# Graph attention and MoE FFN on one core: in the first step, VectorE's maxima of tile 2 moved behind tile 1's tail and the weight low parts, and TensorE's expert pairs taken term by term

**Profiler page.** How to read it: one execution, slowest core, us unless ns; L and a number is a source line. 1 busy time by engine, 2 the same in 40 slices (tenths; PEclk the granted TensorE clock), 3 DMA queues, 4 the chain that set the end, 5 groups by cost and what they waited for, 6 DMA issues and landing times.

```text
span 360.8 us, 7625 instructions
## 1 busy us (share of the span) xinstructions
PE 337.7 (94%) x2925; PEld 235.2 (65%) x2925; DVE 287.5 (80%) x744; ACT 208.2 (58%) x393; POOL 137.8 (38%) x132
## 2 busy tenths in 40 slices
PE   8799969896299999999999999999999999999996
PEld 3354535782159669679579589588488497597563
DVE  5977787999948968978979879779779779685564
ACT  3579986698039448457467377287287286361130
POOL 5663342531116336336236246156056146152120
PEclk9769996998889999999999999999999999999999
DMA  7982933260003002002002002002002000000000
GB/s 224 276 232 102 211 79 116 63 187 3 0 2 90 0 16 78 0 16 76 0 17 76 0 16 77 1 16 76 0 19 68 0 16 2 0 19 2 0 16 13
DMA packets 10393, 19.90 MB, mean 55 GB/s; under 512 B 1973, under 2 KB 7333, under 8 KB 10357
## 3 DMA queue, kind: packets, MB, share of 16 engines
q1 hardware_dynamic: 10356, 19.41, 19.0%
HBM read 18.01 MB, written 1.39 MB: 54 GB/s over the span
## 4 chain that ended last, share of the span: by engine, by line
PE 78%; DVE 12%; ACT 4%; issue 3%; POOL 1%; DMA 1%; DVEq 0%
PE psum L1321 14%; PE psum L1357 10%; PE psum L1358 10%; PE psum L1361 10%; PE psum L1285 6%; PE psum L1280 6%; PE psum L1281 6%; PE psum L1268 3%; DVE ew L810 3%; PE psum L1223 2%; PE psum L1342 1%; PE psum L1339 1%; PE psum L1338 1%; PE psum L1250 1%; PE psum L1299 1%
## 5 line engine op out<-in xcount | busy, mean ns | idle before, releaser
L530 POOL TENSOR_TENSOR work<-work 128x992 f16<-128x992 f32 (+3 forms) x33 | 71.6, 2169 | 51.8 <-ACT work L643 51.8
L1357 PE MATMUL psum<-ew,h_hi 128*128 128x512 f16 x176 | 68.2, 387 | 9.6 <-DVE ew L810 9.6
L1358 PE MATMUL psum<-ew,h_hi 128*128 128x512 f16 x176 | 68.2, 388 | 0.0
L1321 PE MATMUL psum<-flat_hi,in_hi 128*128 128x124 f16 (+1 forms) x352 | 57.9, 217 | 0.2 <-POOL flat_lo L534 0.2
L1321 PE MATMUL psum<-flat_hi,in_lo 128*128 128x124 f16 (+1 forms) x352 | 57.9, 217 | 0.0
L1321 PE MATMUL psum<-flat_lo,in_hi 128*128 128x124 f16 (+1 forms) x352 | 57.9, 217 | 0.0
L1280 PE MATMUL psum<-v_hi,work 128*128 128x257 f16 x242 | 56.0, 277 | 0.2 <-ACT work L643 0.2
L1281 PE MATMUL psum<-v_lo,work 128*128 128x256 f16 x242 | 55.9, 276 | 0.0
L1048 DVE SCALAR_TENSOR_TENSOR acc_o<-psum,comb,acc_o 128x256 f32<-128x256 f32 x43 | 20.8, 483 | 32.5 <-PE psum L1361 32.2
L1361 PE MATMUL psum<-ew,h_lo 128*128 128x512 f16 x176 | 46.5, 388 | 0.0
L539 POOL TENSOR_TENSOR h_lo<-hid,h_hi 128x496 f16<-128x496 f32 (+1 forms) x22 | 30.0, 1362 | 36.7 <-ACT h_hi L672 36.7
(11 more groups left out here) (187 smaller groups left out, 661.3 us busy)
## 6 DMA issues: line engine op xcount, KB each, us to landing
adj_sb<-adj SPq DMA_DIRECT2D x11, 592.4 KB
stage<-ex_out SPq DMA_DIRECT2D x8, 512.0 KB, 3.7
out<-acc_o SPq DMA_DIRECT2D x11, 112.0 KB
xall<-x SPq DMA_DIRECT2D x1, 1120.0 KB
xall<-x SPq DMA_DIRECT2D x2, 512.0 KB, 5.0
stage<-sh_in SPq DMA_DIRECT2D x2, 512.0 KB, 10.5
stage<-ex_in SPq DMA_DIRECT2D x2, 512.0 KB, 11.9
adj_sb<-adj SPq DMA_DIRECT2D x10, 63.5 KB
```

The costliest lines, as they stand in the source:

```text
L530: nc.gpsimd.tensor_tensor(scored(p_lo[:, u], t, u), scored(prob[:, u % 2], t, u), scored(p_hi[:, u], t, u), ALU.subtract).then_inc(plo_don ...
L1321: ins = mm(bank[:, c * P:c * P + rows(t)], lhsT=a[:, w, k, cols], rhs=b[:, k, 0:rows(t)], start=(n == 0), stop=(n == len(terms) - 1))
L1357: mm(bank, lhsT=h_hi[:, 1, k, :], rhs=ew[:, 0, k, cols], start=(k == 0), stop=False)
L1358: mm(bank, lhsT=h_hi[:, 1, k, :], rhs=ew[:, 1, k, cols], start=False, stop=False)
```

**Timings so far.**

- time, median of 3 runs: 361.03 us (360.97 to 362.32)
- profiled execution, own time: 362.54 us
- its span in the profile: 360.8 us
- busy: PE / DVE / ACT / POOL: 337.7 / 287.5 / 208.2 / 137.8 us
- chain that ended last: PE / DVE / ACT: 78% / 12% / 4%

**Computes.**

```python
x = x + gnn(layernorm(x), adj, W, a, wtrans)      # x: 1354 x 256
x = x + ffn(layernorm(x), ...)

def gnn(inp, adj, W, a, wtrans):
    h = inp @ W
    e = leaky_relu(h @ a[:F] + (h @ a[F:]).T, 0.2)
    att = softmax(where(adj > 0, e, -1e12), axis=1)
    neg = -softmax(where(adj > 0, -e, -1e12), axis=1)
    return elu(concatenate([att @ inp, neg @ inp], axis=1) @ wtrans)

def ffn(x, ...):                                  # 8 experts, 2 groups of 4, top 2
    flat = layernorm(x) * ln_scale + ln_bias
    out_shared = swiglu(flat @ shared_in_w.T) @ shared_out_w.T + shared_out_b
    comb, cnt = route(flat)                       # weight of each expert for each row
    h_expert = swiglu(flat @ expert_in_w.T)       # 512 wide, one for all experts
    routed = cnt @ expert_out_bias
    for e in range(8):
        routed = routed + comb[:, e:e+1] * (h_expert @ expert_out_weight[e].T)
    return out_shared + routed
```

**Modification.** On VectorE, `prepare_start`, both `prepare_max` and `prepare_shift` of tile 2 move from between the weight low parts to behind `tail_end(1)`; `add_shared(0)` and `tail_start(1)` come directly behind low part 9, and low parts 10 to 13 keep their order but stand closer together. On ScalarE, `elu_part(1)` moves ahead of the ramps of tile 2. On TensorE, pairs 0 and 1 start on weight high parts alone and are taken by term: highs of both, h lows of both, weight lows of both; pair 2 follows in the same order of terms, waiting for each low part by itself; `mrow_part(2)` comes last, behind pair 2. No instruction is added or removed other than waits.

```diff
@@ scalar, first_tile
                 weight_hi(13)
+                elu_part(1)
                 ramps(2)
                 mrow_copy(2)
-                elu_part(1)
@@ vector, first_tile
                 weight_lo(9)
+                add_shared(0)
+                tail_start(1)
+                weight_lo(10)
+                weight_lo(11)
+                add_pair(0, 0)
+                weight_lo(12)
+                weight_lo(13)
+                tail_middle(1)
+                add_pair(0, 1)
+                tail_end(1)
                 prepare_start(2)
                 prepare_max(2, 0)
-                weight_lo(10)
                 prepare_max(2, 1)
                 prepare_shift(2)
-                add_shared(0)
-                tail_start(1)
-                weight_lo(11)
-                add_pair(0, 0)
-                tail_middle(1)
-                weight_lo(12)
-                weight_lo(13)
-                add_pair(0, 1)
-                tail_end(1)
                 add_pair(0, 2)
@@ tensor
+            def first_high(p, first_weight):
+                pe.wait_ge(hhi_done[1], 1)
+                bank = f_ps[PAIR_BANK[p]]
+                cols = slice(2 * p * C, (2 * p + 2) * C)
+                for k in range(KH):
+                    pe.wait_ge(w_hi, BY_ACT_DVE.index(first_weight + k) + 1)
+                    mm(bank, lhsT=h_hi[:, 1, k, :], rhs=ew[:, 0, k, cols], start=(k == 0), stop=False)
+
+            def first_h_low(p):
+                bank = f_ps[PAIR_BANK[p]]
+                cols = slice(2 * p * C, (2 * p + 2) * C)
+                pe.wait_ge(hlo_done[1], 1)
+                for k in range(KH):
+                    mm(bank, lhsT=h_lo[:, 1, k, :], rhs=ew[:, 0, k, cols], start=False, stop=False)
+
+            def first_weight_low(p, first_weight):
+                bank = f_ps[PAIR_BANK[p]]
+                cols = slice(2 * p * C, (2 * p + 2) * C)
+                for k in range(KH):
+                    low_done(pe, first_weight + k)
+                    ins = mm(bank, lhsT=h_hi[:, 1, k, :], rhs=ew[:, 1, k, cols], start=False, stop=(k == KH - 1))
+                ins.then_inc(pair_mm, 1)
@@ tensor, first_tile
                 shared_out(0)
-                low_done(pe, 9)
-                expert_pair(0, 0)
-                expert_pair(0, 1)
+                first_high(0, 6)
+                pe.wait_ge(cnt_copied, 1)
+                first_high(1, 6)
+                first_h_low(0)
+                first_h_low(1)
+                first_weight_low(0, 6)
+                first_weight_low(1, 6)
+                pe.wait_ge(so_used, 1)
+                first_high(2, 10)
+                first_h_low(2)
+                first_weight_low(2, 10)
                 mrow_part(2)
-                low_done(pe, 13)
-                expert_pair(0, 2)
```

**Predicted.** VectorE's queue was taken to bound the kernel where the change acts: the second step starts 2.4 us earlier, the low clock gives most back, net gain 0.4 us, so 360.6 us, range 359.2 to 361.9.

**Outcome.** The kernel now needs 0.64% less time.

| | before | changed |
|---|---|---|
| first comparison, median of 12 runs each | 361.35 us (360.8 to 362.8) | 359.6 us (357.95 to 360.6) |
| ratio, first comparison | | 0.9936, 95% interval 0.9915 to 0.9956 |
| second comparison, median (19 and 12 runs) | 360.56 us (359.12 to 362.51) | 360.03 us (358.38 to 361.83) |
| ratio, second comparison | | 0.9984, 95% interval 0.9957 to 1.0011 |
| span in the trace | 360.8 us | 356.3 us |

The first comparison shows 0.64% less time, clear of its interval; the second, of the same two kernels, 0.16% less, which is not clear. Within one comparison the single runs of a kernel lie up to 3.5 us apart, more than either difference. Over all their timed runs, in these and the comparisons of the experiments, the kernel before has a mean of 360.88 us (75 runs) and the changed one of 359.67 us (24 runs): 1.2 us less, 0.7 to 1.7 us at 95%.

What follows compares the result with a forecast made beforehand.

Steps and rivals of the forecast that it cites:

- That the low parts are done early, and the maxima then bound the step: First step's end: low 13 at about 93 us, pair 2's end at about 94, then the path goes through the maxima.
- That the low clock falls on the start of step 2: TensorE, shifts and pair 3 after some 6 us idle: 4 us at half speed, stretch ends at 105.8 instead of 106.21 us.
- The step of 2.4 us: Start of the second step: about 100.6 us instead of 102.98, after transposes and copy of about 0.9 us.
- That VectorE's mask column is ready 16.6 us after low part 9 starts: VectorE: the same 15.2 us of work from 84.2 us plus 0.3 us net, mask column ready at about 99.7 us.
- a wait for pair 0: VectorE waits on pair 0, which now ends later; 0.3 us net allowed, less the slow first maximum.
- the slow first maximum: VectorE's first maximum: its slowness was subtracted from the wait on pair 0, leaving 0.3 us net.
- a wait 1.5 us longer: Strongest way to the other side: VectorE waits 1.5 us longer for pair 0, slow stretch still on second step, 362.2 us.

**Why the prediction was right on the path and wrong on the size.**

The forecast was 360.6 us (range 359.2 to 361.9), 0.4 us under before: the second step starts 2.4 us earlier, and the low clock takes 2.0 us of that back. Measured were 359.6 against 361.35 us (ratio 0.9936, 0.9915 to 0.9956) and, when both kernels were timed once more, 360.03 against 360.56 us (0.9984, 0.9957 to 1.0011). Both times lie in the range, but the first gain, 1.75 us, is over four times the forecast one.

**Main cause.** The change takes pair 2's twelve matmuls, 2.6 us at full clock, from behind the last weight low part, and leaves two transposes and a copy behind the mask column, VectorE's last result that the second step waits for. With TensorE's idle gap filled by dummy matmuls in both kernels, so that its clock stayed at full speed, the stretch from low part 9 to the second shifts of step 2 took 21.00 us in the kernel before and 19.53 us in the changed one: 1.5 us, 0.4% of the time. In the one the last low part was done 15.11 us after low part 9 started and the first shifts came 2.66 us later; in the other the mask column was done after 15.46 us and the shifts came 0.83 us later. This is one trace each: the medians of these two filled kernels (358.33 and 357.84 us) are only 0.5 us apart, not clear of noise. Over all timed runs without fill, 75 of the kernel before and 24 of the changed one, the changed kernel is 1.2 us faster (0.7 to 1.7 us). Behind those shifts all eight traces run for the same 254.6 us. Whole pairs with the new order on VectorE gave the same start of step 2 (16.28 us after low part 9 started, against 16.39), and so did the order by term with the maxima in their old place (16.47 us): in the traces either half is enough.

**That the low parts are done early, and the maxima then bound the step.** Right. TensorE waited 6.11 us for the mask column in the changed kernel, after 6.75 us for a low part before.

**That the low clock falls on the start of step 2.** Right in place and size: the second shifts came 5.20 us behind the first (5.2 forecast, 3.23 before). But the low clock is not what makes the gain small, as the kernel before lost about as much to it: filling its gap shortened its stretch from 22.5 and 23.1 us (two traces) to 21.0, and filling the changed kernel's from 21.6 to 19.5. The step of 2.4 us is a gain over a kernel whose pair 2 ran at the low clock (4.73 us, against 2.60 with the gap filled), so taking 2.0 us off it was sound arithmetic.

**That VectorE's mask column is ready 16.6 us after low part 9 starts. This is the term that was mis-sized.** It was 15.46 us in the first trace of the changed kernel (80.09 us to the column's end at 95.55). The forecast set a wait for pair 0 against the slow first maximum, which it expected to become faster, and put 0.3 us on top, with no row for that wait. The maximum did get faster, from 2.49 to 1.57 us, and in this trace nothing was set against it: that is 0.9 of the 1.2 us, and the 0.3 us are the rest. Whether the wait comes depends on the clock while pairs 0 and 1 run. In the first trace it was at full speed there (the first eight matmuls took 1.90 us), and VectorE never waited. In a second trace of the same kernel it was low (3.43 us), VectorE waited 1.33 us for pair 0, the column came after 16.88 us (81.99 to 98.87) and the stretch was 22.84 us, where the forecast amounts to 22.7. So the forecast fits one of two courses that this kernel takes, and the other is 1.25 us shorter. That the sum fits the slow course so closely is partly luck, as the wait was a guess. (The forecast's own time for a wait 1.5 us longer adds up to 362.1 us, not 362.2.)

**That the part ahead of the change stays as it was.** This was not even put as a step, and it is the larger part of the difference between the first two traces. Low part 9 started at 83.07 us in the one and 80.09 us in the other; across eight traces it started anywhere from 80.1 to 83.1 us, and in two of the kernel before at 83.07 and 81.96 us. The instructions up to there are the same. Of the 3.0 us, 1.7 arise at 20 to 25 us: TensorE was busy from 20 to 24 us in both traces, at a granted clock of 0.50 in the one and 1.00 in the other, and the copy that waits for these matmuls started at 25.79 and 23.60 us. Of the 4.5 us between the two spans, 3.0 are this and 1.55 the change. That the changed program itself tends to an early start isn't shown, nor quite ruled out: its five traces, variants included, have starts from 80.1 to 82.0 us, and the three of the kernel before, with and without fill, from 81.1 to 83.1 us. This variation is also the likeliest reason why the two comparisons of the same pair of kernels differ by 0.5%: the kernel before alone had medians of 361.35, 360.7 and 360.56 us in the three comparisons. The Trainium skill, page "TensorE: Matmul & The Clock Gate", section "What's actually happening", says that the windows by which the clock is decided run freely and don't start with the kernel, so that the point of transition varies between runs. By that page the same kernel takes different courses, and the traces agree: two of the kernel before spend 4.73 and 4.08 us on pair 2, two of the changed kernel 1.90 and 3.43 us on the first eight matmuls.

**The chances.** The forecast gave 0.7 to a difference within 0.5% and 0.2 to faster by over 0.5%. The first comparison (0.64%) fell into the second class, the later one (0.16%) into the first, and the mean over all runs gives 0.3%: with single runs up to 3.5 us apart, which class came was in part chance. The traces give the change 1.5 us with the clock held, 0.9 to 1.55 us where the clock stayed up for pair 0, and between 0.3 us gain and 0.36 us loss where it was low. How often it is low there wasn't measured: it was low for some of these matmuls in both traces of before and in one of the changed kernel, and in none of the five others, whichever order TensorE had.

**What to carry to other kernels.**

Before a difference between two traces is explained, find the last unchanged instruction in both and subtract its start; here two thirds of the gain between the two traces lay ahead of it. When the last work of a step waits for another engine's product, do all of that work that doesn't need it first, so that one short instruction is left behind the wait; but look at what the reordering makes late elsewhere, as with pair 0, whose last matmul moved from twelfth to twentieth place. The kernel that kept whole pairs on TensorE had the same start of its second step without that risk. Where TensorE idles for several us ahead of its busiest part, matmuls on constant data into a free bank bought up to 2.1 us in the traces, more than the reordering itself (1.5 us).

**What the runs showed of the hardware.**

- TensorE's clock after an idle gap has chance in it. After gaps of 6.1 to 6.8 us the first matmuls ran at half speed in all four traces that have such a gap. Ahead of pairs 0 and 1 every trace has a gap of 2.4 to 2.9 us, and in three of the eight the clock was low from the first matmul behind it on, or fell within the first twelve. In the kernel with whole pairs it fell twice more, about 1.3 and 1.6 us after gaps of 2.40 and 2.43 us had ended; with the maxima in their old place it was low right behind a gap of 2.86 us.
- VectorE's masked maximum (two operands in SBUF, 1354 wide) takes 1.56 us, but 2.49 us when it starts beside GpSimd's h low, in all four traces with the old order, as at 82.35 us beside the one of 82.02 to 83.41 us above, and 1.56 to 1.57 us in all four with the new one, where GpSimd does nothing beside it. The Trainium skill, page "SBUF — State Buffer", section "Who interferes with whom", says that a VectorE instruction with two SBUF inputs contends with a GpSimd instruction that reads SBUF, and that the later one is blocked until the other is done. The trace agrees: the 0.93 us more are about the 1.06 us that GpSimd's instruction still had to run.
